# Graph network on one core: labels scattered before x is all gathered, the first sum begun at iteration 24, x turned when it is added, one scan for two halves, and set-up loads by 96 rows

### What is the reference?

```python
h = relu(layernorm(x))
x = x + segment_sum(h[src] * edge_weight[:, None], dst)          # layer 0
h = relu(layernorm(x))
feat = h                                                         # layer 1: four steps
for _ in range(4):
    msgs = (einsum('nd,khd->knh', feat, W) + b[:, None])[edge_type_4, src]
    a = segment_sum(msgs, dst)
    feat = gru_cell(a, feat, w_ih, w_hh, b_ih, b_hh)
x = x + feat
# layer 2: messages from [x_out[src], edge_attr] with weights by edge type
# layer 3: attention over the edges of each dst, softmax per dst
```

### Which lines change?

In set-up, loads of whole rows cover 96 partitions and the rest of each array comes in loads of its own; weights of several matrices come in one load, biases as rows that TensorE transposes; index tables are made ahead of the masks, and a seventh mask row is stored. In the node pass 25 chunks of x are gathered before the labels are scattered, the other 24 between the gathers of h. The gathered x is no longer transposed into a table: it is transposed in the iteration that adds it and read from PSUM. The sum begins at iteration 24. One scan runs over both halves of a chunk on 128 partitions, and the first half's last column, times the new mask, is added to the second half.

```diff
-X0_END = (C + 1) // 2
-TURN = 30
+TURN = 24
+SUMMED = TURN + (C + 1) // 2 + 1
+X_EARLY = 25
...
-    m.m8 = dram("masks", [6, EP], U8)
+    m.m8 = dram("masks", [7, EP], U8)
...
-        N_EDGE, N_LATE, N_WEIGHTS = 9, 6, 65
+        N_WEIGHTS = 24
...
-            for k in range(3):
-                eng.dma_start(raw_w[rows, HR + k, rows], ins["L1_gnn_w_hh"][k * D:(k + 1) * D]).then_inc(s_w, 16)
-                eng.dma_start(raw_w[rows, IR + k, rows], ins["L1_gnn_w_ih"][k * D:(k + 1) * D]).then_inc(s_w, 16)
-            for k in range(4):
-                eng.dma_start(raw_w[rows, WK + k, rows], ins["L1_gnn_W"][k]).then_inc(s_w, 16)
+            stack = "k d e -> d k e"
+            eng.dma_start(raw_w[rows, HR:HR + 3, rows], ins["L1_gnn_w_hh"].rearrange("(k d) e -> d k e", k=3)).then_inc(s_w, 16)
+            eng.dma_start(raw_w[rows, IR:IR + 3, rows], ins["L1_gnn_w_ih"].rearrange("(k d) e -> d k e", k=3)).then_inc(s_w, 16)
+            eng.dma_start(raw_w[rows, WK:WK + 4, rows], ins["L1_gnn_W"].rearrange(stack)).then_inc(s_w, 16)
             eng.dma_start(raw_w[rows, ATT, rows], ins["L3_gnn_W"]).then_inc(s_w, 16)
...
+        def load_bias(eng, row, count, vector):
+            eng.dma_start(bias_rows[row:row + count], vector.unsqueeze(1).to_broadcast([count, 2, D])).then_inc(s_w, 16)
+
+        def load_biases(eng):
+            split = "(k d) -> k d"
+            load_bias(eng, B_R, 3, ins["L1_gnn_b_hh"].rearrange(split, d=D))
+            load_bias(eng, B_TMP, 2, ins["L1_gnn_b_ih"][0:2 * D].rearrange(split, d=D))
+            load_bias(eng, B_IN, 1, ins["L1_gnn_b_ih"][2 * D:3 * D].rearrange(split, d=D))
+            load_bias(eng, B_K, 4, ins["L1_gnn_b"])
+            load_bias(eng, B_3, 1, ins["L3_gnn_bias"].rearrange(split, d=D))
 
...
         def load_rows(eng, to, name, s):
-            eng.dma_start(to[0:full], ins[name][0:full * L].rearrange("(r j) -> r j", j=L)).then_inc(s, 16)
+            eng.dma_start(to[0:WIDE], ins[name][0:WIDE * L].rearrange("(r j) -> r j", j=L)).then_inc(s, 16)
 
         def load_rest(eng, to, name, s):
+            eng.dma_start(to[WIDE:full], ins[name][WIDE * L:full * L].rearrange("(o j) -> o j", o=1)).then_inc(s, 16)
             eng.dma_start(to[full:full + 1, 0:rest], ins[name][full * L:E].rearrange("(o j) -> o j", o=1)).then_inc(s, 16)
 
         @block.sync
...
-            load_rows(sp, raw[:, DST], "dst", s_edges)
-            sp.dma_start(raw[0:1, PREV, 1:L], dst[0:L - 1].rearrange("(o j) -> o j", o=1)).then_inc(s_edges, 16)
-            sp.dma_start(raw[1:full, PREV], dst[L - 1:full * L - 1].rearrange("(r j) -> r j", j=L)).then_inc(s_edges, 16)
-            sp.dma_start(raw[0:full, NEXT], dst[1:full * L + 1].rearrange("(r j) -> r j", j=L)).then_inc(s_edges, 16)
-            load_rest(sp, raw[:, DST], "dst", s_edges)
+            load_rows(sp, raw[:, DST], "dst", s_idx)
+            sp.dma_start(raw[0:WIDE, NEXT], dst[1:WIDE * L + 1].rearrange("(r j) -> r j", j=L)).then_inc(s_idx, 16)
+            sp.dma_start(raw[1:WIDE + 1, PREV], dst[L - 1:(WIDE + 1) * L - 1].rearrange("(r j) -> r j", j=L)).then_inc(s_more, 16)
+            load_rows(sp, raw[:, ET3], "edge_type_3", s_more)
+            sp.wait_ge(s_wfill, 1)
             load_weights(sp, 0)
+            load_biases(sp)
             sp.wait_ge(s_u8, 1)
-            sp.dma_start(m.m8.rearrange("a (r j) -> r a j", j=L), u8[:]).then_inc(s_out, 16)
-            sp.wait_ge(s_out, 16)
+            masks = m.m8.rearrange("a (r j) -> r a j", j=L)
+            sp.dma_start(masks[0:WIDE], u8[0:WIDE]).then_inc(s_out, 16)
+            sp.dma_start(masks[WIDE:R], u8[WIDE:R]).then_inc(s_out, 16)
...
-            nc.vector.memset(raw[:, 0:4], int(FAR))
-            nc.vector.memset(raw[:, 4:6], 0)
-            nc.vector.memset(ewf[:], 0.0)
-            nc.vector.memset(nt[:], 0)
+            nc.vector.memset(raw[96:R, 0:4, rest - 1:L], int(FAR))
+            nc.vector.memset(raw[96:R, 4:6, rest:L], 0)
+            nc.vector.memset(raw[0:1, PREV, 0:1], int(FAR))
+            nc.vector.memset(ewf[96:R, rest:L], 0.0)
+            nc.vector.memset(nt[:], 0).then_inc(s_fill, 1)
...
+            dve.wait_ge(s_idx, 48)
+            dve.wait_ge(s_idx_rest, 96)
+            ch.then(nc.vector.tensor_tensor(m.gn[:], raw[:, DST], raw[:, NEXT], ALU.is_equal))
+            nc.vector.tensor_copy(flat[:, 0], raw[:, SRC])
+            nc.vector.tensor_copy(flat[:, 1], raw[:, DST])
+            nc.vector.scalar_tensor_tensor(out=flat[:, 2], in0=m.gn[:], scalar=FAR, in1=raw[:, DST], op0=ALU.mult,
+                                           op1=ALU.add).then_inc(s_flat, 1)
+            dve.wait_ge(s_more, 64)
+            dve.wait_ge(s_more_rest, 128)
             nc.vector.tensor_tensor(u8[:, 0], raw[:, DST], raw[:, PREV], ALU.is_equal)
             for k in range(3):
-                nc.vector.tensor_scalar(u8[:, 1 + k], raw[:, ET4], float(k + 1), None, ALU.is_equal)
+                nc.vector.tensor_scalar(u8[:, 2 + k], raw[:, ET4], float(k + 1), None, ALU.is_equal)
             for k in range(2):
-                ins_ = nc.vector.tensor_scalar(u8[:, 4 + k], raw[:, ET3], float(k + 1), None, ALU.is_equal)
-            ins_.then_inc(s_u8, 1)
+                ins_ = nc.vector.tensor_scalar(u8[:, 5 + k], raw[:, ET3], float(k + 1), None, ALU.is_equal)
+            nc.vector.tensor_tensor(u8[:, 1], raw[:, DST], raw[:, PREV, 0:1].to_broadcast([R, L]), ALU.is_equal).then_inc(s_u8, 1)
             nc.vector.tensor_tensor(m.gf[:], raw[:, DST], raw[:, PREV], ALU.is_equal)
...
-    with eng.Fori(0, X0_END - 6) as k:
+    with eng.Fori(0, TURN - 5) as k:
-    for j in range(X0_END - 2, TURN):
-        body(j, False)
-    body(TURN, True)
-    body(TURN + 1, True)
-    with eng.Fori(0, NI - 1 - (TURN + 2)) as k:
-        body(k + TURN + 2, True)
-    for j in range(NI - 1, max(NI + 3, TURN + X0_END)):
+    body(TURN - 1, False)
+    for j in range(TURN, TURN + 3):
         body(j, True)
+    with eng.Fori(0, SUMMED - 3 - (TURN + 3)) as k:
+        body(k + TURN + 3, True)
+    for j in range(SUMMED - 3, NI + 3):
+        body(j, j < SUMMED)
 
...
-            pool.wait_ge(s_init, 1)
-            for c in range(C):
-                if c >= RING:
-                    stored_x(c - RING)
+            def gather_x(c):
                 for j in range(8):
                     nc.gpsimd.indirect_dma_start(
                         out=xg[:, c % RING, j * D:(j + 1) * D], out_offset=None, in_=m.ins["x"],
                         in_offset=bass.IndirectOffsetOnAxis(ap=m.dst_i[:, 8 * c + j:8 * c + j + 1], axis=0)).then_inc(s_xg[c % RING], 16)
+
+            def gather_h(c):
+                if c >= 2:
+                    pool.wait_ge(s_lb, 2 * (c - 1))
+                for j in range(8):
+                    nc.gpsimd.indirect_dma_start(
+                        out=g[:, c % 2, j, :], out_offset=None, in_=m.ht,
+                        in_offset=bass.IndirectOffsetOnAxis(ap=m.src_i[:, 8 * c + j:8 * c + j + 1], axis=0)).then_inc(s_g[c % 2], 16)
+
+            for c in range(X_EARLY):
+                if c >= RING:
+                    stored_x(c - RING)
+                gather_x(c)
                 if c >= 1:
                     store_x(c - 1)
-            store_x(C - 1)
-            for c in range(C - RING, C):
+            store_x(X_EARLY - 1)
+            for c in range(X_EARLY - RING, X_EARLY):
                 stored_x(c)
             for h in range(2):
                 pool.wait_ge(s_hxs[h], landed(NI - 1 - h, h, 1))
@@ -792,13 +800,18 @@
                     in_=m.slot[:, t:t + 1], in_offset=None, bounds_check=flat_limit, oob_is_err=False).then_inc(s_lab[h], 16)
             for h in range(2):
                 pool.wait_ge(s_lab[h], 128 * ((C + 1 - h) // 2))
+            begun, stored = X_EARLY, X_EARLY
             for c in range(C):
-                if c >= 2:
-                    pool.wait_ge(s_lb, 2 * (c - 1))
-                for j in range(8):
-                    nc.gpsimd.indirect_dma_start(
-                        out=g[:, c % 2, j, :], out_offset=None, in_=m.ht,
-                        in_offset=bass.IndirectOffsetOnAxis(ap=m.src_i[:, 8 * c + j:8 * c + j + 1], axis=0)).then_inc(s_g[c % 2], 16)
+                due = min(C, max(c + 4, X_EARLY + (c + 1) * (C - X_EARLY) // C))
+                for k in range(stored, begun):
+                    stored_x(k)
+                stored = begun
+                for k in range(begun, due):
+                    gather_x(k)
+                gather_h(c)
+                for k in range(begun, due):
+                    store_x(k)
+                begun = due
 
...
             def turn_in(j, u, summing):
                 if u == 0:
                     pe.wait_ge(s_f0r, 16 * j + 16)
-                    if not is_below(j, 1):
-                        pe.wait_ge(s_f0, 2 * j)
-                    if summing:
-                        c = window(j, -1)
-                        if isinstance(c, int) and c < 0:
```

(134 more changed lines are left out.)

114 lines of the change are left out of this document (45 added, 69 removed).

### Where does the old version spend its time?

The page is one execution under the profiler, slowest core; times in us unless marked ns, Lnnn a source line. Parts: engine busy times, 40 slices in busy tenths (PEclk is TensorE's granted clock), DMA queues, the critical chain, the costliest instruction groups (busy, mean ns, idle before and its releaser), DMA issues. The chain is left out here.

```text
span 6163.6 us, 70318 instructions
## 1 busy us (share of the span) xinstructions
PE 4053.6 (66%) x13096; PEld 2023.0 (33%) x13096; DVE 4204.0 (68%) x6515; ACT 2686.9 (44%) x4808; POOL 4179.7 (68%) x3983
## 2 busy tenths in 40 slices
PE   0029999508888759997997898799978871113221
PEld 0015555304444434443443444344434430001110
DVE  4769999509999957776776777677756655556431
ACT  1347777406666635554554555444433332220000
POOL 4778888874444457765775777577657767774777
PEclk9999999859999969998999999999989995555555
DMA  4876665305555544443443444355445652323331
GB/s 137 289 256 220 226 203 188 106 10 182 183 181 181 183 127 124 121 121 98 122 120 104 116 122 123 107 139 141 132 109 145 150 133 75 80 77 96 99 97 53
DMA packets 689524, 843.32 MB, mean 137 GB/s; under 512 B 171078, under 2 KB 327213, under 8 KB 689396
## 3 DMA queue, kind: packets, MB, share of 16 engines
q1 hardware_dynamic: 556664, 715.00, 35.3%
q0 software_dynamic: 129648, 125.85, 10.9%
q10 hardware_dynamic: 3084, 1.14, 0.1%
HBM read 420.11 MB, written 425.30 MB: 137 GB/s over the span
## 5 line engine op out<-in xcount | busy, mean ns | idle before, releaser
L418 POOL DMA_INDIRECT step_g<-f_rows,lab_i x1568 | 1562.4, 996 | 666.9 <-issue 470.4
L799 POOL DMA_INDIRECT nd_g<-h_and_label,src_i x392 | 395.6, 1009 | 462.6 <-ACT sgn_t L1028 354.8
L1487 DVE COPY_PREDICATED step_p_m<-step_mask,step_wb 128x512 f32<-128x512 uint8 x588 | 412.2, 701 | 351.7 <-ACT step_wb L1434 311.2
L1395 PE MATMUL step_p_w<-step_gT,wT 128*128 128x512 f32 x1176 | 609.6, 600 | 6.2 <-ACT step_wb L1434 6.2
L790 POOL DMA_INDIRECT h_and_label<-slot,lab_at x392 | 523.3, 1335 | 127.3 <-issue 123.8
L776 POOL DMA_INDIRECT nd_xg<-in_x,dst_i x392 | 478.9, 1222 | 190.4 <-issue 119.1
L2037 POOL DMA_INDIRECT out<-attend_o,last_i x392 | 409.3, 1044 | 178.9 <-issue 118.9
L418 POOL DMA_INDIRECT typed_g<-h_rows,lab_i x392 | 403.3, 1029 | 186.5 <-issue 119.2
L1103 DVE SCALAR_TENSOR_TENSOR nd_pre<-nd_p_n,bias,nd_rg 128x512 f32<-128x512 f32 x392 | 292.7, 747 | 306.7 <-ACT nd_rg L975 262.0
L418 POOL DMA_INDIRECT logits_g<-h_rows,lab_i x392 | 371.7, 948 | 152.9 <-issue 119.2
L1434 ACT ACTIVATE step_wb<-step_p_w,bias 128x512 f32<-128x512 f32 x588 | 400.9, 682 | 131.5 <-PE step_p_w L1395 131.5
(11 more groups left out here) (281 smaller groups left out, 9873.9 us busy)
## 6 DMA issues: line engine op xcount, KB each, us to landing
f_rows<-nd_ro SPq DMA_DIRECT2D x294, 256.0 KB, 2.0
h_rows<-nd_cen SPq DMA_DIRECT2D x98, 512.0 KB
step_mask<-masks SPq DMA_DIRECT2D x392, 128.0 KB
step_fT<-f_turned SPq DMA_DIRECT2D x196, 256.0 KB
f_turned<-step_fn SPq DMA_DIRECT2D x147, 256.0 KB, 2.1
f_rows<-step_rows SPq DMA_DIRECT2D x147, 256.0 KB
h_and_label<-nd_hx SPq DMA_DIRECT2D x49, 528.0 KB
f_rows<-nd_h SPq DMA_DIRECT2D x49, 512.0 KB, 3.1
```

Source lines behind the costliest of these rows:

```text
L418: nc.gpsimd.indirect_dma_start(out=g[:, c % RING, j, :], out_offset=None, in_=table, in_offset=bass.IndirectOffsetOnAxis(ap=idx[:, 8 * c + ...
L799: nc.gpsimd.indirect_dma_start(out=g[:, c % 2, j, :], out_offset=None, in_=m.ht, in_offset=bass.IndirectOffsetOnAxis(ap=m.src_i[:, 8 * c + ...
L1395: pe.matmul(p_w[:], lhsT=m.wT[:, WK + k, :], rhs=gT[:, h], start=True, stop=True).then_inc(s_w, 1)
L1487: nc.vector.copy_predicated(p_m[h][:], mask[:, h, k], wb[:, k - 1]).then_inc(s_sel, 1)
```

### How fast was the old version?

| | |
|---|---|
| median of 3 runs | 6162.02 us (6157.03 to 6166.02) |
| profiled execution, its span | 6165.41 us, 6163.6 us |
| busy share PE, DVE, ACT, POOL | 66%, 68%, 44%, 68% |
| mean granted TensorE clock | 0.871 |
| set-up | from 0 to 83 us |
| normalizing loop | from 83 to about 402 us |
| GRU loop and first sum | from 414 to about 2247 us |
| the two half scans of a chunk | 1265 and 1286 ns |
| GpSimd from 83 to 420 us, x gathers | 251 instructions in 337 us, 1.34 us each with the gaps |

### What was predicted before the run?

The node pass was taken as bound in turn by GpSimd, TensorE and, while summing, VectorE. Set-up 35 us, the stall some 155 and shorter iterations the rest: 242 us off 6162, giving 5920 us, between 5855 and 5980.

### What happened to the run time?

The kernel now needs 2.3% less time.

The kernel after takes 6018.47 us, median of 4 runs (6014.36 to 6032.83), against 6161.85 us before: a ratio of 0.977, 95% interval 0.975 to 0.979, or 143 us less. 5920 us was forecast, with 5980 as the upper bound.

What follows compares the result with a forecast made beforehand.

Steps and rivals of the forecast that it cites:

- the main gain: Node pass, where summing begins: labels scattered ahead of half the x gathers take some 155 us off the stall.
- the step I trusted least: Set-up: rows spread by 96 and 24 weight loads for 65 should save about 35 us.
- The stall: Node pass, where summing begins: of the 204.0 us standstill some 50 us stay and 150 go.
- the labels' time: GpSimd's label scatters in the node pass: start near 365 us, take the same 650 us, end near 1015.
- The summed iteration: Node pass while summing, at VectorE's pace: one scan and an addition for two scans, 36 us instead of 37.7.
- turning x falls on TensorE: Summed half of the node pass: turning x costs TensorE time where it has slack; no size given.
- My remark on three users of one bank: Strongest way to end slower: sharing a PSUM bank and alternating gathers stretch iterations to 47 us, about 6195 us; slower 0.03.
- GpSimd needs 35 us an iteration: Summed iterations: 16 gathers of h, eight of x and a store, about 35 us, just under the 36.
- The tail: End of the node pass: three tail iterations of 25 us instead of six, ending the pass near 2005.

### Why was the prediction too low?

**The direction and the main gain were right.** The prediction said that the label scatters, moved ahead of half of the x gathers, would shorten the one stall where summing begins. The labels' place in GpSimd's order is the main cause of the measured gain: the first gathered rows of h, which all engines wait for when summing begins, came after a stall of 204.0 us before and of 100.2 us after. With the rest of the change kept and all of x gathered ahead of the labels again, the stall was 312.2 us and the kernel took 6227.6 us, 209 us more than the 6018.5 after and more than the 6161.9 before. No run put the start of the sum back from iteration 24 to 30, nor x into its transposed table, so what the label order is worth without these is not measured. Next come the one scan and the new set-up. With two scans put back the kernel took 6065.1 us, 47 us more; with the old set-up put back 6057.4 us, 39 us more. I had said about 35 us for set-up, the step I trusted least; its end moved by 46 to 50 us and 39 of the total are seen.

What set-up waited for is in the traces. Before, VectorE stood 36.0 us for edge rows, until those of an edge type had landed, and TensorE 9.2 us, then VectorE 6.2 us, for those of the biases; after, VectorE waited 5.4 us for `dst` rows and 2.1 us for the weights of the edges. The DMA from 12 to 28 us before, and from 6 to 16 us after (window and its length; busy us and instructions of PE, its weight loads, VectorE, ScalarE, GpSimd; granted clock, DMA share, GB/s):

```profile
12.00:28.00 16.00, 0.00 (x0) 0.00 (x0) 0.00 (x0) 0.00 (x0) 0.00 (x0) 1.00 0.15 47
```

```profile
6.00:16.00 10.00, 0.58 (x4) 0.61 (x5) 3.02 (x5) 0.00 (x0) 7.66 (x14) 1.00 1.12 184
```

The loads of 97 rows kept 15% of the 16 DMA engines busy at 47 GB/s. The window after, which holds loads of 96 rows and of weights, shows a share of 1.12 (the times of packets are added up), all of the engines, at 184 GB/s. The Trainium skill, "DMA: Bandwidth & Descriptors", section "Why a DMA increments its semaphore by 16 and not by 1", says that a transfer is spread over the largest number of engines up to 16 that divides the slowest dimension on both of its sides, 16 for 96 partitions and one for 127. By that rule 97 rows go to one engine and 96 rows to all 16. The traces agree: before, three queues had such loads under way, and they took 6.6, 5.6 and 3.0% of the 16 engines, each about one sixteenth or less. No run separated the loads by 96 rows from the fewer weight loads and the index tables made first.

**The stall: the labels' time was taken as fixed.** I moved the labels' 650 us to an earlier start and put their end at 1015 us, leaving a stall of 50 us. They ended at about 1042, after 682 us, 27 us later than I had put it. The loop in turn reached iteration 24 at 954 us instead of 975, mostly because normalizing ended earlier, and waited there for the labels. So the stall was 100.2 us and not 50, a little over half of the error from the labels' pace. That pace depends on what runs beside them, which the trace of before shows (windows of 50 us, the same columns):

```profile
900.00:950.00 50.00, 49.70 (x181) 26.14 (x180) 46.47 (x70) 38.67 (x66) 40.12 (x27) 1.00 0.61 205
...
1200.00:1250.00 50.00, 0.00 (x0) 0.00 (x0) 0.00 (x0) 0.00 (x0) 38.11 (x40) 0.50 0.02 1
```

Beside the GRU loop 27 labels are issued in 50 us, 1.85 us each; in the stall 40, 1.25 us each. A shorter stall has fewer labels at the cheap rate: 204 us held about 160 of the 392, 100 us hold about 80, and 80 x 0.6 = 48 us is about the size of what was missing (36 us). With a stall of 312.2 us the 392 labels took 599 us; by the two rates it would be some 575. What in the GRU loop slows the labels, its engines or its transfers, no run separates. Summing began some 25 us later than I had put it.

**The summed iteration: this is the step that failed.** I read the stage as bound by VectorE, took the saved scan off its 37.7 us, rounded down, and wrote 36 us an iteration; it was 39.7 us. Times 25 that is 92 us, nearly all of the 98 us between 5920 and 6018. The saving itself was real: with two scans put back the iteration grew by 1.1 us in the mean and the kernel by 47 us. What I left out is what the change adds in the same stage:

- I had said that turning x falls on TensorE, which has slack there. The cost was not TensorE's time. The PSUM bank p_in now holds x until VectorE has added it. PE stands in front of its next turn into p_in until then, and in its program the centring of x1 and the next gates come behind that turn. With x copied out of p_in by ScalarE the kernel took 5994.7 us, 24 us less, and the iteration 38.3 us. The mean granted clock from 1150 to 1900 us rose with it from 0.93 to 0.95, so part of the 24 us may be faster matmuls and not the wait alone. My remark on three users of one bank had the right place and named it only as the unlikely way to end slower.
- I had said that GpSimd needs 35 us an iteration, just under VectorE's 36, and so costs nothing. It needed 38 (from 1043.3 to 1979.3 us for 24.5 iterations): its gathers of h took 1146 ns each instead of the 1009 before, and it waited for ScalarE only 11.4 us in the whole pass. (The 1.34 us for an x gather, too, was short: the 251 instructions it was read from were 224 gathers and 27 stores, so 1.50 us a gather with its share of the stores.) With the late x gathers left out the kernel took 6004.7 us, 14 us less (groups of runs differ by up to 5 us in the kernel before), and the iteration 38.85 us. With x copied as well, all of that price lies in two of the 24 iterations. Up to then a chunk of x is gathered ahead of every second chunk of h, but the rule `max(c + 4, ...)` puts one ahead of each of the chunks 42 to 45 of h. There ScalarE waits for gathered rows (its timeline after):

```profile
1921.23 2.02 ACT L1023 ACTIVATE nd_w<-nd_g,ew_t 128x64 f32<-128x64 f32 x8 [4.95 <-DMA nd_g<-h_and_label,src_i]
1946.00 2.02 ACT L1023 ACTIVATE nd_w<-nd_g,ew_t 128x64 f32<-128x64 f32 x8 [7.67 <-DMA nd_g<-h_and_label,src_i]
```

  The two iterations take 42.1 and 46.2 us, and 46.3 and 45.1 us where x is copied out of p_in; with the late gathers left out as well they take 37.6 and 37.3 us. A more even schedule was not run.
- Both together gave 5981.2 us and 37.6 us: the two costs add up, 37 us, and 1.6 us an iteration above my 36 stay. About 0.6 of these is my rounding (37.7 less 1.1 is 36.6), and 0.2 that the iteration before was 37.9 us. From 1450 to 1900 us VectorE is busy 93.2% before and 91.1% with both edits, 35.3 and 34.2 us an iteration: the saved work is all there, and its idle time is up from 2.6 to 3.3 us. In that stretch VectorE's waits for PE's nd_p_n are up from 12.3 to 27.0 us, 1.2 us an iteration, and its other waits down by 0.5. That leaves 0.7 us an iteration, some 17 us in all.

Why PE is late there is shown in part. This is PE's timeline after (start, us, [wait before]), and VectorE's instruction that waited for it:

```profile
1606.80 0.63 PE L478 MATMUL nd_p_out<-ident,nd_fT 128*128 128x128 f32 x4 [2.67 <-DVE nd_fT L1120]
1609.11 1.09 PE L478 MATMUL nd_p_in<-ident,nd_f0r 128*128 128x128 f32 x4 [1.68 <-DVE nd_x1T L1199]
1609.99 1.91 PE L919 MATMUL nd_p_s<-center,nd_x1T 128*128 128x128 f32 x8
1611.69 1.92 PE L846 MATMUL nd_p_r<-nd_f0T,wT 128*128 128x512 f32 x2
1613.40 1.71 PE L849 MATMUL nd_p_n<-nd_f0T,wT 128*128 128x512 f32 x2
1614.94 1.02 PE L851 MATMUL nd_p_z<-nd_f0T,wT 128*128 128x512 f32 x2
...
1629.70 1.06 PE L919 MATMUL nd_p_s<-center,nd_x1T 128*128 128x128 f32 x8
1630.59 1.02 PE L846 MATMUL nd_p_r<-nd_fT,wT 128*128 128x512 f32 x2
1631.45 1.02 PE L849 MATMUL nd_p_n<-nd_fT,wT 128*128 128x512 f32 x2
```

```profile
1615.30 0.75 DVE L1094 SCALAR_TENSOR_TENSOR nd_pre<-nd_p_n,bias,nd_rg 128x512 f32<-128x512 f32 x1 [3.88 <-PE nd_p_n L849]
```

Behind the two waits the centring and the gates r and n take 1.91, 1.92 and 1.71 us; in the iteration's other chunk they take 1.06, 1.02 and 1.02. The granted clock from 1609.8 to 1613.2 us is 0.50, the lower of its two levels, so 2.4 of VectorE's 3.88 us are slower matmuls. Before, the clock is granted at 0.52 from 1598.0 to 1601.4 us, also behind a long wait of PE, but there the centring is not in it:

```profile
1598.84 1.08 PE L452 MATMUL nd_p_in<-ident,nd_fs 128*128 128x128 f32 x4 [4.10 <-DVE nd_fs L1180]
1599.72 1.91 PE L833 MATMUL nd_p_r<-nd_fT,wT 128*128 128x512 f32 x2
...
1615.99 0.63 PE L452 MATMUL nd_p_in<-ident,nd_fs 128*128 128x128 f32 x4 [1.81 <-DVE nd_fs L1180]
...
1621.26 1.16 PE L912 MATMUL nd_p_s<-center,nd_x1T 128*128 128x128 f32 x8 [1.19 <-DVE nd_x1T L1202]
```

VectorE's next wait for nd_p_n is 0.69 us in that place, and 2.24 us with both edits. The mean granted clock is the same before and with both edits (0.95 from 1450 to 1900 us). So where the slow stretch falls, in front of what VectorE waits for, is a likely cause of the last 0.7 us; no run moved it alone, and it stays argued.

**The tail** was given three iterations, 75 us. Counted in the same way (25 iterations of 39.7 us from 1055 us on) it was some 60 us. That closes the sum for the pass, which ended at 2107 us and not at 2005: 25 us for the start of the sum, 92 for the iterations, less 15 for the tail.

### What carries over to other kernels?

In a stage where the busiest engine was idle 14% of the time, its work still counted fully (1.04 us added cost 1.1 us in the mean and 2.3 us in undisturbed iterations), but so did new waits of an engine that feeds it: price the handovers a change adds, not only the work it removes. A mean over iterations can hide that the cost sits in two of them: look at each one's length before calling it a pace. An operand read straight from a PSUM bank keeps that bank until its reader has run; where PE needs the bank next, a copy by an engine with idle time can be cheaper than none: here it gained 24 us. And the time of a stream of small transfers is a rate that depends on what runs beside it, so when it is moved, its time has to be worked out again.

### What did the runs show that I had not expected?

- GpSimd's label scatters: 1.25 us each alone, 1.85 us beside the GRU loop; 392 of them took 599, 646 and 682 us, with stalls of 312, 204 and 100 us in which nothing else ran.
- Adding a ScalarE copy of 0.58 us to each of 49 chunks made the kernel 24 us faster.
- Interleaving 192 gathers and 24 stores with those of h, about 290 us of GpSimd's time by the pace ahead of the labels (200 gathers from 34.4 to 330.0 us, 1.5 us each), cost 14 us of the kernel's time, against 209 us for having them all ahead of the labels.
- 1.04 us of VectorE work an iteration, put back, cost 2.3 us in the iterations that no gathers disturb, with the mean granted clock down from 0.94 to 0.92.
